# A two-direction GRU scan with group normalization: x loaded by two queues, weights later, two waits of the scan in another order

## The edit

Each piece of x now names a queue. Upper pieces are loaded by both: SyncE issues the half for partitions 0 to 63, ScalarE the half for partitions 64 to 127. Lower pieces go to one of the two queues in turn, and the list of pieces is cut in another way. ScalarE issues the prologue's weights behind piece 2 and the scan's weights behind piece 8. On VectorE the preparation of the weights (`bz`, `wo`, `wr_minus`, `br`) stands behind the statistics and the bias instead of ahead of the first tile. In `make_t1` the wait for r is named before the wait for the product hn.

```diff
--- before.py
+++ after.py
@@ -48,10 +48,15 @@
     PAIRS = TILES // 2
     HALF = PX // 2
 
-    PIECES = [("low", 2), ("low", 2)] + [("high", 4), ("low", 4)] * 4 + [("low", 4), ("low", 4), ("low", 2), ("low", 1),
-                                                                       ("low", 1)]
-    assert sum(n for kind, n in PIECES if kind == "low") == TILES
-    assert sum(n for kind, n in PIECES if kind == "high") == PAIRS
+    PIECES = [("low", 2, "sp"), ("low", 2, "act"), ("high", 4, "both"),
+              ("low", 4, "sp"), ("low", 2, "act"), ("high", 4, "both"),
+              ("low", 4, "sp"), ("low", 4, "act"), ("high", 4, "both"),
+              ("low", 4, "sp"), ("low", 2, "act"), ("high", 4, "both"),
+              ("low", 2, "sp"), ("low", 2, "act"), ("low", 1, "sp"), ("low", 1, "act"), ("low", 1, "sp"),
+              ("low", 1, "act")]
+    PROLOGUE_WEIGHTS_BEHIND, WEIGHTS_BEHIND = 2, 8
+    assert sum(n for kind, n, _ in PIECES if kind == "low") == TILES
+    assert sum(n for kind, n, _ in PIECES if kind == "high") == PAIRS
     LOW, HIGH = slice(0, D), slice(D, P)
     HALVES = (LOW, HIGH)
     QUARTERS = [slice(32 * k, 32 * (k + 1)) for k in range(4)]
@@ -174,9 +179,18 @@
         def pieces():
 
             first = {"low": 0, "high": 0}
-            for kind, n in PIECES:
-                yield kind, first[kind], n
+            for kind, n, queue in PIECES:
+                yield kind, first[kind], n, queue
                 first[kind] += n
+
+        def load_piece(engine, k, i, kind, first, n, queue):
+
+            px = slice(first * TILE, (first + n) * TILE)
+            there = slice(k * HALF + px.start, k * HALF + px.stop)
+            if kind == "high":
+                engine.dma_start(x_high[HALVES[k], px], x_px[P:C, there]).then_inc(piece_loaded[i], 16)
+            elif queue == ("sp", "act")[k]:
+                engine.dma_start(x_low[:, px], x_px[0:P, px]).then_inc(piece_loaded[i], 16)
 
         def line_of(grid, c, t):
 
@@ -241,14 +255,8 @@
         @block.sync
         def _(sp):
 
-            for i, (kind, first, n) in enumerate(pieces()):
-                px = slice(first * TILE, (first + n) * TILE)
-                if kind == "low":
-                    sp.dma_start(x_low[:, px], x_px[0:P, px]).then_inc(piece_loaded[i], 16)
-                else:
-                    for k in range(2):
-                        there = slice(k * HALF + px.start, k * HALF + px.stop)
-                        sp.dma_start(x_high[HALVES[k], px], x_px[P:C, there]).then_inc(piece_loaded[i], 16)
+            for i, piece in enumerate(pieces()):
+                load_piece(sp, 0, i, *piece)
 
             for i, pair in enumerate(pair_order):
                 px = slice(pair * TILE, (pair + 1) * TILE)
@@ -316,9 +324,15 @@
 
         @block.scalar
         def _(act):
-            act.dma_start(pro, prologue_weights).then_inc(w_loaded, 16)
-            act.dma_start(wts[:, :], weights).then_inc(w_loaded, 16)
             act.preload_act_table(ACT.Sigmoid)
+
+
+            for i, piece in enumerate(pieces()):
+                load_piece(act, 1, i, *piece)
+                if i == PROLOGUE_WEIGHTS_BEHIND:
+                    act.dma_start(pro, prologue_weights).then_inc(w_loaded, 16)
+                if i == WEIGHTS_BEHIND:
+                    act.dma_start(wts[:, :], weights).then_inc(w_loaded, 16)
             act.wait_ge(bias_step, 1)
             b_in = w_at["b_ih"][0] + 2
             for k in (1, 3):
@@ -617,19 +631,7 @@
             for c in range(2):
                 dve.memset(h[:, c, 1, :], 0.0).then_inc(h_zeroed, 1)
 
-            dve.wait_ge(w_loaded, 32)
-            dve.tensor_tensor(bz[:, :], b_ih[:, 1:2], b_hh[:, 1:2], ALU.add).then_inc(w_ready, 1)
-            dve.tensor_scalar(wo[:, :, :], wo[:, :, :], 0.25, None, ALU.mult).then_inc(w_ready, 1)
-            for lanes in HALVES:
-                dve.tensor_scalar(wr_minus[lanes, :], wh[lanes, 0, lanes], -1.0, None, ALU.mult).then_inc(w_ready, 1)
-
-
-            dve.memset(br[:, :], 0.0).then_inc(br_step, 1)
-            dve.wait_ge(br_step, 1)
-            dve.tensor_scalar(br[:, :], br[:, :], b_ih[:, 0:1], b_hh[:, 0:1], ALU.add, ALU.add).then_inc(br_step, 1)
-
-
-            for i, (kind, first, n) in enumerate(pieces()):
+            for i, (kind, first, n, _) in enumerate(pieces()):
                 dve.wait_ge(piece_loaded[i], 16 if kind == "low" else 32)
                 for m in range(first, first + n):
                     at, src = (m, x_low) if kind == "low" else (TILES + m, x_high)
@@ -676,6 +678,17 @@
             stat(dve.tensor_tensor(bseq[:, :], stat_ps[:, 16:17], weight("bi"), ALU.add))
             after(STATS)
 
+            dve.wait_ge(w_loaded, 32)
+            dve.tensor_tensor(bz[:, :], b_ih[:, 1:2], b_hh[:, 1:2], ALU.add).then_inc(w_ready, 1)
+            dve.tensor_scalar(wo[:, :, :], wo[:, :, :], 0.25, None, ALU.mult).then_inc(w_ready, 1)
+            for lanes in HALVES:
+                dve.tensor_scalar(wr_minus[lanes, :], wh[lanes, 0, lanes], -1.0, None, ALU.mult).then_inc(w_ready, 1)
+
+
+            dve.memset(br[:, :], 0.0).then_inc(br_step, 1)
+            dve.wait_ge(br_step, 1)
+            dve.tensor_scalar(br[:, :], br[:, :], b_ih[:, 0:1], b_hh[:, 0:1], ALU.add, ALU.add).then_inc(br_step, 1)
+
 
             for pair in range(1, PAIRS, 2):
                 for back in range(2):
@@ -685,11 +698,11 @@
 
             def make_t1(t, c):
 
+                dve.wait_ge(r_ready[c], t + 1)
                 if t == 0:
                     dve.wait_ge(n_has_x[c], 2)
                 else:
                     dve.wait_ge(pre_n[c], t)
-                dve.wait_ge(r_ready[c], t + 1)
                 dve.tensor_tensor(t1_sb[:, c, :], hn_ps[c][:, 0:N], r[:, c, :], ALU.mult).then_inc(t1_ready[c], 1)
 
             def make_t2(t, c):
```

## The program it belongs to

```python
# x: (8, 192, 128, 128), D = 64
def _gru_scan(seq, W_ih, W_hh, b_ih, b_hh):
    x_gates = einsum('ntd,gd->ntg', seq, W_ih) + b_ih
    def step(h, xg):
        hg = h @ W_hh.T + b_hh
        xr, xz, xn = split(xg, 3); hr, hz, hn = split(hg, 3)
        r = sigmoid(xr + hr)
        z = sigmoid(xz + hz)
        n = tanh(xn + r * hn)
        return (1 - z) * n + z * h
    ...
def _scan_direction(x, ..., transpose, reverse):
    seq = xs.reshape(b * A, T, c) @ Wi.T + bi
    out = _gru_scan(seq, ...) @ Wo.T + bo
v = _gn(x)            # mean and variance over 6 channels x 128 x 128
x + (right(v) + down(v) + left(v) + up(v)) / 4
```

## The kernel as it stood

| | us |
|---|---|
| median of 3 timed runs (lowest to highest) | 463.85 (462.65 to 466.66) |
| time of the profiled execution | 461.42 |
| its span, slowest of 8 cores (fastest core) | 459.6 (453.1) |
| VectorE begins the statistics / ends the last tile | 16.36 / 63.06 |
| VectorE begins the projection's first copy | 74.36 |

### Its profile

The page is one execution under the profiler, slowest core; times in us unless marked ns, Lnnn a source line. Parts: engine busy times, 40 slices in busy tenths (PEclk is TensorE's granted clock), DMA queues, the critical chain, the costliest instruction groups (busy, mean ns, idle before and its releaser), DMA issues.

```text
span 459.6 us, 19388 instructions; the slowest of 8 cores (453.1 to 459.6 us)
## 1 busy us (share of the span) xinstructions
PE 388.0 (84%) x8122; PEld 290.2 (63%) x8122; DVE 339.6 (74%) x1159; ACT 266.8 (58%) x1043; POOL 235.3 (51%) x533
## 2 busy tenths in 40 slices
PE   0000099989999999999999899999999999998993
PEld 0000093228888888888887688888888888875551
DVE  0544773338888888888888788888888888886993
ACT  1000002338888888888887788888888888870000
POOL 1100005005777777777776677777777777772000
PEclk9999999999999999999999999999999999999998
DMA  8999900000000000000000000000000000004998
GB/s 206 202 223 220 337 8 1 0 0 5 4 3 4 5 3 4 4 3 4 4 3 4 4 4 5 3 4 4 4 4 4 3 4 4 3 4 134 342 338 285
DMA packets 9951, 27.55 MB, mean 60 GB/s; under 512 B 1544, under 2 KB 1544, under 8 KB 8584
## 3 DMA queue, kind: packets, MB, share of 16 engines
q1 hardware_dynamic: 5808, 18.88, 15.3%
q10 hardware_dynamic: 4056, 7.45, 5.0%
HBM read 13.73 MB, written 12.58 MB: 57 GB/s over the span
## 4 chain that ended last, share of the span: by engine, by line
DVE 46%; ACT 16%; PE 15%; issue 7%; DVEq 0%; POOL 0%
DVE bank L698 17%; DVE t_sb L693 17%; ACT n_gate L372 16%; DVE u L709 11%; PE bank L598 7%; PE bank L440 3%; PE bank L445 3%; DVE x_low L724 0%; PE bank L417 0%; DVE seq_rows L684 0%; DVE seq_cols L684 0%; DVEq L65 0%; PE bank L478 0%; ACT h_turned L377 0%; POOL h L300 0%
## 5 line engine op out<-in xcount | busy, mean ns | idle before, releaser
L300 POOL TENSOR_TENSOR h<-v,u 128x128 f32<-128x128 f32 x256 | 116.6, 455 | 111.0 <-DVE u L709 111.0
L522 PE MATMUL bank<-h,wts 64*64 64x128 f32 x2024 | 166.0, 282 | 0.1
L522 PEld LDWEIGHTS bank<-h,wts 64*64 64x64 f32 x2024 | 104.3, 132 | 46.2 <-POOL h L300 46.2
L306 POOL TENSOR_TENSOR hsum<-hsum,h 128x128 f32<-128x128 f32 x256 | 118.7, 464 | 0.1
L709 DVE SCALAR_TENSOR_TENSOR u<-bank,n_gate 128x128 f32<-128x128 f32 x256 | 74.7, 292 | 39.8 <-ACT n_gate L372 39.6
L516 PE MATMUL bank<-u,wr_minus 64*64 64x128 f32 x1012 | 102.4, 279 | 0.0
L372 ACT ACTIVATE n_gate<-bank 128x128 f32<-128x128 f32 x256 | 71.1, 278 | 47.5 <-DVE bank L698 47.5
L522 PE MATMUL bank<-v,wts 64*64 64x128 f32 x1012 | 97.5, 269 | 0.0
L368 ACT ACTIVATE bank<-bank,bz 128x128 f32<-128x128 f32 x256 | 84.9, 332 | 0.5 <-PE bank L522 0.5
L698 DVE TENSOR_TENSOR bank<-bank,t_sb 128x128 f32<-128x128 f32 x256 | 76.7, 300 | 8.8
L693 DVE TENSOR_TENSOR t_sb<-bank,r 128x128 f32<-128x128 f32 x256 | 74.7, 292 | 3.2 <-ACT r L361 1.3
(11 more groups left out here) (74 smaller groups left out, 588.3 us busy)
## 6 DMA issues: line engine op xcount, KB each, us to landing
x_low<-x SPq DMA_DIRECT2D x6, 1024.0 KB, 41.4
x_high<-x SPq DMA_DIRECT2D x8, 512.0 KB, 28.0
out<-x_low SPq DMA_DIRECT2D x16, 256.0 KB, 4.2
out<-x_low ACTq DMA_DIRECT2D x16, 256.0 KB, 4.4
out<-x_high SPq DMA_DIRECT2D x16, 128.0 KB, 3.7
out<-x_high ACTq DMA_DIRECT2D x16, 128.0 KB, 4.3
x_low<-x SPq DMA_DIRECT2D x3, 512.0 KB, 13.5
hsum<-prologue_weights ACTq DMA_DIRECT2D x1, 576.0 KB, 7.6
```

The costliest lines, as they stand in the source:

```text
L300: pool.tensor_tensor(h[:, c, t % 2, :], v[:, c, :], u[:, c, :], ALU.subtract).then_inc(h_made_or_added, 1)
L306: pool.tensor_tensor(px, px, lanes_of(h[:, c, t % 2, :], c), ALU.add).then_inc(h_made_or_added, 1)
L522: last = pe.matmul(ps[lanes, 0:N], wh[lanes, gate, lanes], what[lanes], start=False, stop=True, skip_group_check=True)
```

## A guess before measuring

The prediction took the kernel, where the change acts, to be bound by the arrival of x. It summed 463.85 - 18 (load) + 0.5 (preparation) to about 446 us, range 439 to 455.

## On the chip

Slower: a run takes 1.3% more time than it did.

| | before | after |
|---|---|---|
| median, all timed runs (us) | 465.25 (4 runs) | 469.95 (4 runs) |
| lowest to highest (us) | 462.65 to 467.04 | 467.04 to 471.10 |
| ratio after / before, 95% interval | | 1.013 (1.0079 to 1.0181) |
| time of the profiled execution (us) | 461.42 | 470.01 |
| its span, slowest core (us) | 459.6 | 468.2 |

What follows compares the result with a forecast made beforehand.

Steps and rivals of the forecast that it cites:

- The step on the preparation: Between the bias and the projection's copies: the weights' preparation, 1.4 us of VectorE, mostly hides behind TensorE; perhaps 0.5 us shows.
- The step on the load: Load of x at the head: 320 to 385 GB/s on two queues, statistics ending at 45 us, 18 us saved.
- Its first half: Load of x: the low rate, 195 to 240 GB/s, is the cost of the half-wide transfers of 64 partitions.
- Its second half: Load of x: both halves of an upper piece together on two queues bring most of the stretch nearer the fast rate.
- The step on the scan: Scan, t1's waits: naming r first moves t1 a few tens of ns, times 256, either way; counted as nothing, range widened.
- The way named for a slower kernel: Two queues bring no rate, pieces behind weights come late, waits add 0.03 us per substep: near 470 us; slower, chance 0.04.

## Review

### Why the prediction was wrong

Forecast were 446 us, 4% faster, with 439 to 455 as the range. The kernel became 1.3% slower, 469.95 us.

**The main cause of the slowdown is one instruction held by another engine.** The weights' preparation was moved behind bseq (the bias of the projection), the very event that releases GpSimd's 6.93 us memset of `hsum`. VectorE's scaling of `wo`, 0.40 us long in the kernel before, stood beside that memset and took 7.09 us, on all eight cores. TensorE then waited 5.44 us for VectorE's copies, and its next matmuls ran at a lower granted clock (the eight of 1.94 us took 3.33 us on the slowest core, under a granted clock of 0.56, and 3.68 us on the other seven, where on five cores the next eight were slow too). From bseq to the scan's start this made 37.3 us out of 29.6, on the mean of the cores. With the preparation moved ahead of bseq and all else as in the change, the scaling took 0.35 us, the stage 29.6 us and the kernel 463.5 us. With the preparation left in place and only the memset made to wait for it, the same: 29.6 and 463.5 us. With the memset released a little too early, in front of the scaling of `br`, that scaling took 6.86 us instead of 0.35 and the kernel 469.0 us; four copies out of PSUM that stood behind it ended only with it. The Trainium skill states the rule on the page "SBUF — State Buffer", section "Who interferes with whom": a VectorE `tensor_scalar` in a two-port mode and a GpSimd instruction take one shared pair of ports in turn, and the one that issues second is blocked until the first ends. The traces agree in both cases, 7.09 and 6.86 us against a memset of 6.93 that had begun 0.05 and 0.15 us ahead; in which mode the scalings ran they do not show. Copies out of PSUM took 0.74 or 0.75 us beside the same memset where no held scaling stood ahead of them.

**The step on the preparation.** The prediction took the preparation's 1.4 us of VectorE from the old place, where nothing ran beside it, and let 0.5 us of it show. The duration was right for that neighbourhood and wrong for the new one: the stage lost 7.7 us. That the preparation hides in the new place was right by itself, for with the memset held back the stage took 29.6 us. What was missing was GpSimd's timeline at the new place; in the kernel before it already shows a memset of 6.93 us released by bseq.

**The step on the load.** The prediction counted a gain of 18 us, by far its largest term, from x and the weights coming at 320 to 385 GB/s; the last tile's statistics came 0.4 us later than before. Its first half holds: narrow transfers were what held the load back. With the upper pieces loaded as single transfers of 128 partitions (of other channels, for the time alone) the eight cores got 341 GB/s instead of 240, the last statistics began 10.7 us earlier and the kernel took 451.7 us, 3.1% less. Even this is less than the 18 us that were forecast. Its second half fails: two transfers of 64 partitions on two queues do not make one of 128. With all of x in such pairs, with the same bytes of x on each queue, the rate was 283 GB/s, the last statistics came 3.6 us earlier and the kernel took 458.6 us. On the page "SBUF — State Buffer", section "Can I just issue two DMAs to hit both halves?", the Trainium skill answers no and gives +6% for two at once over one alone. The direction agrees here; the size does not: against 218 to 225 GB/s in stretches where upper halves run singly, the pairs' 283 is about 28% more (my ratio, of a mean over cores to one core), and the measurement decides.

In the changed kernel not even that arrived. The profile's list of DMA issues on the slowest core (kilobytes each, median us from issue to landing) shows that the two halves of the upper pieces did not come together:

```profile
x_high<-x SPq DMA_DIRECT2D x4, 512.0 KB, 27.2
x_high<-x ACTq DMA_DIRECT2D x4, 512.0 KB, 35.2
```

ScalarE's queue also carries the weights and other lower pieces, so its halves of the four upper pieces landed 3.5, 8.2, 9.4 and 9.3 us behind SyncE's, and a piece is there only when both are. For much of the load one half ran beside a lower piece and not beside its other half, and that slowed the lower piece as well: from 28 to 32 us on this core the 8 KB packets of the lower piece on SyncE's queue took 541 ns at the median and those of the upper half on ScalarE's 546, where in the kernel before they took 314 once only 128-partition pieces were left. The prediction called such traffic "still somewhat slow" and took 45 us out of its 39 to 47; in truth it is the slow traffic over again. The rate rose by 20 GB/s from 18 to 42 us, and the last upper piece now lies near the end, where the kernel before had only 128-partition pieces left and moved 309 GB/s on the mean from 48 to 54 us; the changed kernel moved 219. The prediction counted the backlog of 9.65 us of statistics at the end as something to win and did not see that the burst behind it was already the load's fast part. Together: last statistics at 59.2 us instead of 58.7. The trace shows the stages; how much of this is due to the uneven queues, to halves beside lower pieces and to the later upper piece was not tried apart.

**The step on the scan.** The prediction counted nothing for the new order of the two waits. The scan became 1.8 us shorter: with the order swapped alone in the kernel before, it took 309.3 us instead of 311.3 and the kernel 463.4 us, ratio 0.9931 (0.9892 to 0.9970). That is 7 to 8 ns for each of 256 substeps, less than the few tens of ns that the prediction allowed for either way, and its sign could not be read from the rows. Why t1 follows u after 0.21 and 0.26 us in turn instead of 0.23 stays open.

**The way named for a slower kernel** ended at 470 us, close to the measured time, but through two queues without gain, late pieces and a longer scan. The first two happened, and with both the last statistics came only 0.4 us later; the scan became shorter, and the 7.7 us came from a place that it did not name, so that the 470 agrees by luck. The range, 439 to 455, was too low as a whole because its sums gave the load at least 16 us (statistics ending at 47 us at the latest instead of 63.06).

### What to carry to other kernels

A duration belongs to its neighbourhood. Before work of VectorE from SBUF to SBUF is moved, look what GpSimd runs at the new place: here a scaling of 0.35 us became 7.09 beside a memset, and either placing it in an idle wait of 4.28 us or holding the memset back by 1.5 us removed all of it.

Read a load's rate by the shape of the transfers underway, and ask whether a new issue order changes the shape or only the order: one transfer of 128 partitions in place of two of 64 gave 341 GB/s and 14 us, two halves in parallel gave 283 GB/s on the mean of the cores, and one half beside lower pieces, in queues out of step, won no time.

### What the runs showed of the hardware that was not expected

- A VectorE `tensor_scalar` from SBUF to SBUF stood for the whole rest of a GpSimd memset that had begun 0.05 us earlier (7.09 us for 0.35 us of work), while `tensor_scalar` from PSUM to SBUF took 0.74 or 0.75 us beside such a memset; but four of these that stood behind a held scaling ended only with it, the first after 6.60 us.
- Two transfers of 64 partitions at once, on two queues and into different halves, moved 260 to 307 GB/s depending on the core, with eight cores loading; single transfers of 128 partitions moved 337 to 344.
- Packets of 8 KB of a 128-partition transfer took 541 ns at the median while a transfer of 64 partitions ran on the other queue, and 314 ns where only 128-partition transfers were underway.
- After 5.44 us without work TensorE's granted clock read 0.56 of 2.4 GHz over the next 3.3 us, and was back at 1.00 in the window behind; on another core it read 0.50 over 3.7 us and 0.75 over the 2.6 us behind them.
